# Edge attention with ScalarE's one-hot columns, a head on each lane, and the sums of tiles 8 to 11 beside the next group's late pairs

**Profiler page.** The page is one execution under the profiler, slowest core; times in us unless marked ns, Lnnn a source line. Parts: engine busy times, 40 slices in busy tenths (PEclk is TensorE's granted clock), DMA queues, the critical chain, the costliest instruction groups (busy, mean ns, idle before and its releaser), DMA issues. The chain is left out here.

```text
span 6947.8 us, 73015 instructions
## 1 busy us (share of the span) xinstructions
PE 4250.8 (61%) x19528; PEld 3203.6 (46%) x19528; DVE 3642.6 (52%) x9098; ACT 1437.5 (21%) x4548; POOL 3186.0 (46%) x2990
## 2 busy tenths in 40 slices
PE   3444466519537763446955878732699237787765
PEld 3443344317424443445743444422588115555554
DVE  7684366721144434662226898954011238888833
ACT  2120255402100011101112545411222000000010
POOL 0481577436547740765723555502675314444400
PEclk9999677659856566558976787865899668888877
DMA  2211444216523320111114656510566334444300
GB/s 75 86 63 61 112 131 129 63 25 206 154 77 103 103 62 5 20 18 33 25 41 137 172 171 178 167 45 19 152 204 200 74 104 111 122 120 122 100 8 27
DMA packets 437422, 664.85 MB, mean 96 GB/s; under 512 B 175509, under 2 KB 308858, under 8 KB 434735
## 3 DMA queue, kind: packets, MB, share of 16 engines
q0 software_dynamic: 153952, 354.45, 19.6%
q1 hardware_dynamic: 262274, 287.63, 13.3%
q10 hardware_dynamic: 20800, 18.09, 0.9%
HBM read 598.14 MB, written 61.67 MB: 95 GB/s over the span
## 5 line engine op out<-in xcount | busy, mean ns | idle before, releaser
L1656 POOL DMA_INDIRECT L3g_edges_other<-L3g_table,L3g_edges_picks x416 | 428.4, 1030 | 576.5 <-PE L3g_edges_sum_ps L1798 271.7
L1656 POOL DMA_INDIRECT L2g_edges_other<-L2g_table,L2g_edges_picks x416 | 418.5, 1006 | 558.1 <-PE L2g_edges_sum_ps L1798 236.4
L1656 POOL DMA_INDIRECT L0g_edges_other<-L0g_other,L0g_edges_picks x416 | 428.1, 1029 | 239.5 <-issue 114.0
L1488 PE MATMUL L1g_edges_sum_ps<-L1g_edges_other,L1g_edges_hot 128*125 128x257 f32 x832 | 384.5, 613 | 195.4 <-DMA L1g_edges_other<-L1g_rows,L1g_edges_picks 115.4
L1464 POOL DMA_INDIRECT L1g_edges_other<-L1g_rows,L1g_edges_picks x416 | 407.4, 979 | 196.0 <-issue 111.2
L1733 ACT ACTIVATE L2g_edges_other<-L2g_edges_other 128x64 f32<-128x64 f32 x1664 | 399.9, 333 | 0.1
L875 POOL DMA_INDIRECT L1f_gat_edges_other<-L1f_gat_other,L1f_gat_edges_record x256 | 251.6, 983 | 309.8 <-DMA L1f_gat_edges_record<-gate_records 228.7
L1488 PEld LDWEIGHTS L1g_edges_sum_ps<-L1g_edges_other,L1g_edges_hot 128*125 128x125 f32 x832 | 220.4, 292 | 358.9 <-DMA L1g_edges_other<-L1g_rows,L1g_edges_picks 212.4
L1522 DVE TENSOR_TENSOR L1g_sums<-L1g_sums,L1g_edges_sum_ps 125x257 f32 x416 | 175.8, 423 | 301.6 <-PE L1g_edges_sum_ps L1488 290.8
L1798 PE MATMUL L2g_edges_sum_ps<-L2g_edges_other,L2g_edges_hot 128*125 128x260 f32 x832 | 320.3, 507 | 20.2 <-DVE all_XT L1951 14.6
L1798 PE MATMUL L0g_edges_sum_ps<-L0g_edges_other,L0g_edges_hot 128*125 128x264 f32 x832 | 293.6, 496 | 54.9 <-DVE all_XT L1951 37.3
(11 more groups left out here) (901 smaller groups left out, 10177.6 us busy)
## 6 DMA issues: line engine op xcount, KB each, us to landing
L2f_experts_tiles_w1s<-in_L_ffn_W SPq DMA_DIRECT2D x34, 1024.0 KB
L2f_experts_tiles_w2s<-in_L_ffn_W SPq DMA_DIRECT2D x34, 1024.0 KB
L0f_experts_tiles_w1s<-in_L_ffn_W SPq DMA_DIRECT2D x34, 512.0 KB
L0f_experts_tiles_w2s<-in_L_ffn_W SPq DMA_DIRECT2D x34, 512.0 KB, 4.3
L2g_edges_kinds<-to_dst_types SPq DMA_DIRECT2D x26, 512.0 KB
L0g_edges_hot_t<-to_dst_local_rows SPq DMA_DIRECT2D x13, 1000.0 KB
L2g_edges_hot_t<-to_dst_local_rows SPq DMA_DIRECT2D x26, 500.0 KB
L3g_edges_hot_t<-to_src_local_rows SPq DMA_DIRECT2D x26, 500.0 KB
```

The source lines that it names most:

```text
L1488: nc.tensor.matmul(sum_ps[k % 4][:], hot[h][:, k, :], other[h][:, k, :], start=True, stop=True)\
L1656: pool.indirect_dma_start(other[h][:, k, 0:rows_w], None, table, bass.IndirectOffsetOnAxis(ap=picks[h][:, k:k + 1], axis=0)).then_inc(gath ...
```

**Old kernel.**

| what | value |
| --- | --- |
| median of 3 runs | 6943.75 us |
| the profiled execution's own time / its span | 6949.53 us / 6947.8 us |
| mean granted TensorE clock | 0.772 of full speed |
| `L2g_edges`, first to last `hot` matmul | 3769.7 to 4557.2 us |
| `L3g_edges`, first to last `hot` matmul | 5744.2 to 6613.2 us |
| busy over the span: PE / DVE / ACT / POOL | 61% / 52% / 21% / 46% |

**Reference program.**

```python
# L2 graph: 4 heads of 64                      # L3 graph: 16 heads, keys of 8, values of 16
mod_k = K[src] + 0.2 * rel[:, None, :]         # ke = k[t] + edge_attr @ Wk_rpe ; qe = q[s]*SCALE + edge_attr @ Wq_rpe
scores = einsum('ehd,ehd->eh', Q[dst], mod_k)  # compat = einsum('ehd,ehd->eh', qe, ke)
seg_max = segment_max(scores, dst)             # m  = segment_max(compat, s)
ex = exp(scores - seg_max[dst])                # ex = exp(compat - m[s])
denom = segment_sum(ex, dst)                   # den = segment_sum(ex, s)
agg = segment_sum(ex / denom[dst] * V[src], dst)  # out = segment_sum(v[t] * ex / den[s], s)
```

**Modification.** For the two stages: (1) `hot` is built on ScalarE, as `relu(1 - |place - local|)`, 8 tiles by nine instructions; (2) for "attributes" alone the line is laid out as 16 lanes of 32 columns, the ends being brought there by a multiplication with a mask (`spread`) and a matmul with `head_of`, and the carries back by a matmul with `row_of_head`, a mask and a reduction; (3) the sums of tiles 8 to 11 go into pairs 4 to 7 of the next group, 12 to 15 stay in the chain at new places. The additive kind keeps its order.

```diff
+        beside = [(2 * u, 2 * u + 1) if u < 4 else (u + 4,) for u in range(pairs)]
+        if additive:
+            while_scanned, while_linked, while_topped, at_end = (24, 25), (26, 27), range(28, size), ()
+        else:
+            while_scanned, while_linked, while_topped, at_end = (), (12,), (13, 14), (15,)
...
-            line, line_to, line_most = (r.sb(n, [1, heads, links_n]) for n in ("line", "line_to", "line_most"))
+            line, line_to, line_most = (r.sb(n, [lanes, lane_heads, links_n]) for n in ("line", "line_to", "line_most"))
...
+                def build(n, q):                       # ScalarE
+                    if n > 0:
+                        act.wait_ge(summed, size * (n - 1) + 8 * (q + 1))
+                    for k in range(8 * q, 8 * (q + 1)):
+                        nc.scalar.activation(hot[:, k, :], self.places[:], ACT.Abs,
+                                             bias=e.local[:, size * n + k:size * n + k + 1], scale=-1.0).then_inc(apart, 1)
+                    act.wait_ge(apart, size * n + 8 * (q + 1))
+                    nc.scalar.activation(hot[:, 8 * q:8 * (q + 1), :], hot[:, 8 * q:8 * (q + 1), :], ACT.Relu,
+                                         bias=1.0, scale=-1.0).then_inc(hot_ready, 1)
...
                 def group(i, h, n, warm, last):        # ScalarE
+                    if not additive:
+                        build(n, 0)
...
                     if attributes:
+                        build(n, 1)
                         return
...
+                        if not additive and k == 8:    # among the weighings of layer 2
+                            build(n, 1)
...
                         for u in range(pairs):         # TensorE
-                            if had and 2 * u < size - tail:
-                                sums(past, past_h, (2 * u, 2 * u + 1))
+                            if had:
+                                sums(past, past_h, beside[u])
...
-                        sums(past, past_h, range(size - tail, size - tail + 2))
+                        sums(past, past_h, while_scanned)
...
+                            ins = nc.tensor.matmul(ends_ps, head_of[:, b, :], spread[:, b].rearrange("p k g -> p (k g)"),
+                                                   start=(b == 0), stop=(b == sets - 1))
...
-                        sums(past, past_h, range(size - tail + 2, size - tail + 4))
+                        sums(past, past_h, while_linked)
...
+                            ins = nc.tensor.matmul(carries_ps[:, b, :], row_of_head[:, b, :], line_most[:, 0, :],
+                                                   start=True, stop=True)
...
-                        sums(past, past_h, range(size - tail + 4, size))
+                        sums(past, past_h, while_topped)
...
                     ins.then_inc(returned, 1)
                     if had:
+                        sums(past, past_h, at_end)
                         pe.wait_ge(factored, n)
...
+                        some = beside[u - 1] if had and u > 0 else ()   # VectorE, pair u
...
-                        if u == 5:
-                            build(n, 0)
...
+                        tt(spread[:], bc(most[:, :, 0:SLOT:SLOT - 1].unsqueeze(3), (rows, sets, 2, size)),
+                           bc(own_tile[:].unsqueeze(1).unsqueeze(1), (rows, sets, 2, size)), ALU.mult).then_inc(chosen, 1)
...
+                        own(tt(picked[:], carries_ps.rearrange("p b (g k) -> p b k g", k=2),
+                               bc(own_tile[:].unsqueeze(1).unsqueeze(1), (rows, sets, 2, size)), ALU.mult))
+                        own(nc.vector.tensor_reduce(carry[:], picked[:], AX.X, ALU.add))
...
-                    build(n, size - tail)
+                    if additive:
+                        build(n, size - tail)
                     if had:
+                        for k in at_end:
+                            add(past, k, block_of)
```

More of the change, by code:

```diff
@@ L1594, in tile_attention @@
             flags = [r.sb(f"flags{h}", [rows, FLAGS]) for h in slots]
-            links = [r.sb(f"links{h}", [1, heads * links_n + 1]) for h in slots]
-            joins = [r.sb(f"joins{h}", [1, 2]) for h in slots]
+            lanes, lane_heads = (heads, 1) if attributes else (1, heads)
+            links = [r.sb(f"links{h}", [lanes, lane_heads * links_n + 1]) for h in slots]
+            joins = [r.sb(f"joins{h}", [lanes, 2]) for h in slots]
             hot_t = [r.sb(f"hot_t{h}", [NP, size, SLOT], BF16) for h in range(rows_ring)]
@@ L1615, in tile_attention @@
                 attr_ps = r.ps("attr_ps", [128, size // 4, 128])
+                own_tile = r.sb("own_tile", [rows, size])
+                head_of, row_of_head = r.sb("head_of", [rows, sets, heads]), r.sb("row_of_head", [heads, sets, rows])
+                spread, picked = r.sb("spread", [rows, sets, 2, size]), r.sb("picked", [rows, sets, 2, size])
+                carry = r.sb("carry", [rows, sets, 2])
+                factors = r.sb("factors", [heads, heads])
+                factor_made, chosen = r.sem("factor_made"), r.sem("chosen")
                 picked_rows = r.sem("picked_rows")
@@ L1625, in tile_attention @@
             factor_room = r.ps("factor_ps", [NP, 512])
-            ends_ps = turn_ps[0:1, 0:2 * sets * rows]
-            carry_ps = [turn_ps[0:rows, 256 + 2 * b:258 + 2 * b] for b in range(sets)]
+            if attributes:
+                ends_ps = turn_ps[0:heads, 0:links_n]
+                carries_ps = turn_ps[0:rows, 256:256 + sets * links_n].rearrange("p (b w) -> p b w", b=sets)
+            else:
+                ends_ps = turn_ps[0:1, 0:2 * sets * rows]
+                carry_ps = [turn_ps[0:rows, 256 + 2 * b:258 + 2 * b] for b in range(sets)]
             factor_ps = factor_room[:, 0:heads]
@@ L1670, in group @@
                           .then_inc(flags_in[h], 16)
-                    for k in range(heads):
+                    for k in range(lane_heads):
                         sp.dma_start(links[h][:, links_n * k + 1:links_n * (k + 1)],
-                                     e.chain[:, bass.ds(links_n * n + 1, links_n - 1)]).then_inc(flags_in[h], 16)
-                    sp.dma_start(joins[h][:, 0:1], e.chain[:, bass.ds(links_n * n, 1)]).then_inc(flags_in[h], 16)
+                                     bc(e.chain[:, bass.ds(links_n * n + 1, links_n - 1)], (lanes, links_n - 1)))\
+                          .then_inc(flags_in[h], 16)
+                    sp.dma_start(joins[h][:, 0:1], bc(e.chain[:, bass.ds(links_n * n, 1)], (lanes, 1)))\
+                      .then_inc(flags_in[h], 16)
                     before = 0 if isinstance(n, int) and n == 0 else size * n - 1
-                    sp.dma_start(joins[h][:, 1:2], e.ends[1:2, bass.ds(before, 1)]).then_inc(flags_in[h], 16)
+                    sp.dma_start(joins[h][:, 1:2], bc(e.ends[1:2, bass.ds(before, 1)], (lanes, 1))).then_inc(flags_in[h], 16)
                     j = h % rows_ring
@@ L1718, in group @@
                         act.wait_ge(linked, n)
-                        nc.scalar.activation(factor[:], shrink[:], ACT.Exp).then_inc(factored, 1)
+                        if attributes:
+                            nc.scalar.activation(factor[:], shrink[:], ACT.Exp).then_inc(factor_made, 1)
+                            act.wait_ge(factor_made, n)
+                            nc.scalar.activation(factors[:], self.ident[0:heads, 0:heads], ACT.Copy, scale=factor[:, 0:1])\
+                                .then_inc(factored, 1)
+                        else:
+                            nc.scalar.activation(factor[:], shrink[:], ACT.Exp).then_inc(factored, 1)
                     act.wait_ge(args_ready, n + 1)
@@ L1842, in group @@
                     if had:
-                        sums(past, past_h, range(size - tail, size - tail + 2))
-                    pe.wait_ge(scanned, sets * (n + 1))
+                        sums(past, past_h, while_scanned)
+                    pe.wait_ge(chosen if attributes else scanned, n + 1)
                     pe.sem_inc(passed, 1)
-                    for k, slot in enumerate((0, SLOT - 1)):
+                    if attributes:
                         for b in range(sets):
-                            at = rows * (sets * k + b)
-                            ins = nc.tensor.matmul(ends_ps[:, at:at + rows], most[:, b, slot:slot + 1],
+                            ins = nc.tensor.matmul(ends_ps, head_of[:, b, :], spread[:, b].rearrange("p k g -> p (k g)"),
+                                                   start=(b == 0), stop=(b == sets - 1))
+                    else:
+                        for k, slot in enumerate((0, SLOT - 1)):
+                            at = rows * k
+                            ins = nc.tensor.matmul(ends_ps[:, at:at + rows], most[:, 0, slot:slot + 1],
                                                    self.ident[0:rows, 0:rows], start=True, stop=True)
@@ L1852, in group @@
                     if had:
```

(80 more changed lines are left out.)

17 lines of the change are left out of this document (9 added, 8 removed).

**Effect.** Run time went down by 1.3%.

The median after the change is 6854.05 us (4 runs, 6851.74 to 6859.57) against 6947.31 us before (4 runs): the ratio is 0.9868, 95% interval 0.9851 to 0.9885, some 93 us less. The profiled execution took 6855.3 us, its span 6853.6 us, the mean granted clock 0.76.

The account below looks back on a forecast made before the run. It took VectorE as the limit of the pairs and VectorE-TensorE hand-over as that of the chain; 73 us from layer 3 and 45 us from layer 2 made 118 us less, about 6825 us, 8 in 10 between 6765 and 6890 us.

Parts of the forecast that it names:

- 73 us from layer 3: Layer 3's 25 groups: net about 2.9 us less a group, 73 us in all.
- 45 us from layer 2: Layer 2's groups, no line to shorten: about 1.8 us less a group, 45 us in all.
- the lanes: Layer 3's line, each group: copy and two scans 2.4 us less; mask, masked carry and reduction about 0.9 us back.
- the new order of the sums: Tiles 8 to 11 out of the chain: about 2 us less a group in layer 3, 2.5 us in layer 2.
- The terms for layer 3: Each group: 2.4 and about 2 us less; 0.9, 0.5 and 0.2 us more; given as net about 2.9 us.
- What the forecast charged to the pairs: Layer 3's pairs: four additions of 0.35 us gained, a build of about 1.1 us lost, 0.2 us more net.
- the chain's gain: Chain without tiles 8 to 11: TensorE answers sooner, about 2 us less in layer 3, 2.5 us in layer 2.
- its forecast sign: Moving tiles 8 to 11 out of the chain makes both layers faster, after some 0.7 us back in each group.
- The strongest way to the other side: Thinner chain leaves TensorE at its lower clock into the pairs: 4 us a group lost, about 6960 us; slower 0.06.
- The forecast's room for them: ScalarE in layer 2: weighing 15.38 us of some 30 us a group, so two builds of 3.3 us each fit.
- the build at the chain's end: Layer 3: the build of 1.20 us leaves VectorE, but TensorE's lookup ends last there (idle 1.52 us).
- The build in the pairs: Layer 3's pairs: VectorE loses a build of about 1.1 us of issue in each group.

**Why the prediction was right, by two errors that met.**

The forecast was 6825 us and the time was 6854.05 us, but not from the places that the forecast named. It had 73 us from layer 3 and 45 us from layer 2; measured over 25 groups, layer 3 gave 90.3 us and layer 2 nothing (775.3 us against 771.1 us). That the total came near is luck: the lanes gave more than forecast, and the new order of the sums, of which a gain was forecast, cost time. (The terms for layer 3 add to 2.8 us a group and not to 2.9, 70 us and not 73; nothing hangs on it.)

A group of 16 tiles has two stretches: the chain, in which the running maximum is handed to and fro between VectorE and TensorE, and eight pairs of tiles, which are scored with VectorE as the limit.

**The main cause** of the gain is the line of layer 3 on 16 lanes. With the line alone put back on one lane, layer 3 rose from 766.9 to 851.8 us and the whole to 6956.38 us, 1.0012 of the kernel before: the other two parts, together, brought nothing. In layer 2 it can be seen that they cancel. It has no lanes; with ScalarE's builds and the old order it took 746.1 us, 25.0 us less than before, and with the new order and VectorE's builds 810.3 us, 39.2 us more. With the lanes and ScalarE's builds but the old order, layer 3 took 710.6 us, 146.6 us less than before; how much of that is the lanes and how much the builds no run shows.

**The lanes, right in mechanism, too small in size.** The forecast took 2.4 us a group from the copy and the two scans and 0.9 us back for the masks. The trace has 0.68 + 2 x 1.21 us down to 0.18 + 2 x 0.21 us, 2.5 us, and 0.68 us back. The lanes are worth 84.9 / 25 = 3.4 us a group, where the forecast's two terms net 1.5 us. The term that was missing is TensorE's: with half as many small matmuls at the two hand-overs VectorE waited 55.6 us less there in 25 groups, 2.2 us a group; some of that went on into the wait for the lookups of the next pairs, 75.0 us with the lanes and 49.4 us without. This term is there only beside the new order: in the kernel before, where sums stood between these steps, VectorE waited 13.5 and 2.3 us at them, no more than the 13.9 and 8.4 us with the lanes.

**The order of the sums: the step that failed.** The forecast took tiles 8 to 11 out of the chain for about 2 us a group less in layer 3 and 2.5 us in layer 2, against some 0.7 us back each, in which a build of about 1.1 us saved in the pairs is already set off. With the sums put back in their old places and all else kept, layer 2 was 29.2 us and layer 3 56.3 us faster: the move cost 1.2 and 2.3 us a group. What the forecast charged to the pairs, four additions of 0.35 us or 1.4 us, was nearly right: they took 1.7 and 1.6 us longer than with the old order, 1.1 and 1.2 us of it VectorE's own work. What failed is the chain's gain, which was to pay for that. The chain was 0.6 us shorter in layer 2 (10.83 against 11.39 us) and 0.6 us longer in layer 3 (12.25 against 11.61 us), where its clock was 0.51 with the new order and 0.82 with the old. The forecast priced the chain with TensorE durations of the kernel before, as if the clock were a given; but with fewer matmuls in it the chain lost clock, and in layer 2 so did the first 10 us of the pairs behind it (0.81, and 0.95 with the old order).

That the clock is the cause was shown by adding work: matmuls of the identity, never read, before TensorE's waits brought both stages to 1.00 (2.4 GHz) and took them from 775.3 to 683.6 us and from 766.9 to 688.5 us, the whole to 6688.36 us. With such fillers in both orders the new order's chain was 1.7 and 1.4 us shorter than the old one's, near the forecast, and the new order 36.2 and 13.2 us the quicker; so its forecast sign holds at the higher clock, and not at the clock that it had. (In layer 2 the old order reached only 0.93 with its fillers, and a part of the 36.2 us may be that.) The Trainium skill, on the page "TensorE: Matmul & The Clock Gate", section "HAM oscillation — how this bites in real kernels", tells of a matmul kernel in which each wait for a DMA puts the clock back to half rate. This trace agrees on the swing, with 0.50 and 1.00 in stretches of one group, though TensorE's waits here are for VectorE and none in the two stages is over 2.9 us.

**The strongest way to the other side** was near this mechanism, priced at 4 us a group and given a chance of 0.06 to end slower. It put the lower clock into the pairs. There it came in part of layer 2's groups: the first 10 us of the pairs were at 0.81 of the clock in the mean, and under 0.75 in 8 of 25 groups. In layer 3 they were at 0.93. Set against the same two orders with fillers, the clock took 1.5 us a group in the pairs of layer 2 and 1.1 us in its chain, but 0.7 and 2.1 us in layer 3. Net the move cost 1.2 and 2.3 us a group, and the lanes outweighed it. Its 6960 us does not follow from its 4 us: from 6825 us they give 6925 us for the 25 groups of one layer and 7025 us for both.

**The builds on ScalarE.** The forecast's room for them was there: a build took 2.41 + 1.04 us against an estimated 3.3 us, and in layer 2 the sums waited for ScalarE 4.4 us in all. With the builds put back on VectorE layer 2 took 35.0 us more, and layer 3 the same, 766.4 against 766.9 us. In layer 3 the build at the chain's end was worth nothing, as forecast: a lookup ends last there, and without the builds VectorE's waits for lookups grew from 32.8 to 75.0 us. The build in the pairs was forecast at 1.1 us a group; without it the pairs were 0.5 us shorter and the chain 0.5 us longer, at 0.51 of the clock and not 0.58. Whether the clock did that was not taken apart. The Trainium skill, page "VectorE: DVE Perf Modes", section "The TRN2 errata — SBUF-src ops pay a fixed extra latency per instruction", gives ScalarE 224 cycles and one for each element at 1.2 GHz; by that the instruction of 1000 columns is an estimated 1.02 us, and the trace has 1.04 us.

**What to carry to other kernels.**

Before matmuls are moved out of a chain of hand-overs, look at the granted clock there and in the stretch behind it: sums that seem to stand in the way may be what keeps TensorE at its higher clock, and their price in the old trace is not the price of the new order. Where TensorE must wait in a chain, matmuls that nobody reads, sized to the waits, can repay themselves; here they took 165.7 us off a kernel of 6854 us. One group read closely shows that a mechanism exists and not what it costs: the group of layer 2 shown here points at the pairs, and the means over all groups at the chain as well, in layer 3 chiefly at the chain. And a change of three parts that lands near its forecast should still be taken apart: here without one part nothing of the gain was left, and without another the kernel was 71.6 us faster.

**What the runs showed of the hardware.**

Fillers before all waits added 21 and 19 matmuls to each group of layers 2 and 3 (4191 against 3139 matmul records in layer 2, two records a matmul), and TensorE's busy time still fell, from 637.19 to 633.47 us in layer 2 and from 672.36 to 644.67 us in layer 3, since everything else on it ran at the higher clock.

A short row of matmuls at the end of the chain was enough to see the level: in a group of layer 2 the two matmuls that spread the factor took 0.58 and 0.56 us in the changed kernel, at 0.50 of the clock, and 0.38 and 0.35 us with fillers before all waits, at 1.00.
